# Folding masked keys into row 0 of the context, dropping the block above the diagonal from the value products, and loading the context transposed

## The chip, the cores and the metric

The kernel runs on one core of a Trainium2 chip. The metric is the device time of one execution in microseconds (us); three runs of the kernel before the change gave 1687.74, 1688.91 and 1689.20 us, median 1688.91 us.

## The reference, cut to what matters

There are 32 batches of 256 rows and 256 features, 16 heads of 64, and 32 experts, of which each row uses one.

```python
x = x + xattn(layernorm(x), ctx, ctx, Wq, Wk, Wv, Wo, bo, mask)
x = x + moe(layernorm(x), router_w, router_b, w1, b1, w2, b2)

# xattn
dots = einsum('bhid,bhjd->bhij', q @ Wq, k @ Wk) * SCALE
dots = where(mask[:, None, None, :], -finfo.max, dots)       # keys that are masked
dots = where(triu(ones, k=1), -finfo.max, dots)              # keys after the query
attn = softmax(dots, axis=-1)
out = einsum('bhij,bhjd->bhid', attn, v @ Wv) @ Wo + bo
```

If the first keys of a batch are masked, the first queries see no key at all. All their 256 scores are then the same number, and the softmax gives each of the 256 keys the weight 1/256, keys after the query included. Both kernels compute this case too; in the inputs here the mask is all False.

## The kernel before, in words

The work has two phases. The first does attention, the residual sum, the second layer norm and the choice of an expert, and writes each row into a list for its expert. The second (from about 1544 us of the profile on) runs the experts over those lists.

The first phase is a loop over the batches, and each batch is eight steps `p`, one for each pair of heads. Each engine has its own program with the same loop, and all its instructions run in written order; semaphores join them. In step `p` TensorE (PE) does, in this order: the scores of pair `p+2` (`score_pair`, into psS), the value products of pair `p-1` (`values`, into psO), the transposes of the probabilities of pair `p` (`probs_t`, into psT), in steps 1 and 5 a part of the output projection (`wo`), and then the uses of the two psR banks that the list `USES` gives for this step: projection chunks of queries, keys and values (`q0` to `q3`, `k0` to `k3`, `v0` to `v3`), the transposes of the normalised x (`xt`), of the context (`ct`) and of the second norm (`x2`), and the router's logits (`lg`). An entry (3, "ct", 1) means: in step 3, for the next batch. The banks alternate along the list (`BANK`), and a use waits until the one before it in its bank has been read.

VectorE (DVE) in a step: masks pair `p+2` and finds its minimum (`masked`), inverts the sums of pair `p+1` and normalises its probabilities (`inverse_sums`, `normalise`), takes the low half of the outputs of pair `p-1` (`lo_o`), then reads psR and does pieces of the norms and of the router. ScalarE (ACT): the exponentials of pair `p+2` (`exps`), the high half of the outputs (`hi_o`), the copy of the transposed probabilities to SBUF (`probs_out`, tile PT), and its psR reads. GpSimd (POOL): two roots (`root1`, `root2`), the bias (`add_bias`), and the scattered writes of the rows (`list_rows`). SyncE (SP) issues the loads (`step_loads`), each behind its own wait, in one order: the mask of the next batch, x of the batch after it, x of this batch again for the residual, the context of the batch after the next.

Scores are computed for three of four 128x128 blocks (the one of queries 0 to 127 and keys 128 to 255 lies above the diagonal). The value products, though, run over all four: PT holds [dead block, keys 1 x queries 1, keys 0 x queries 0, keys 0 x queries 1], and `dead_rows` fills the first with 1/256 for queries without a key.

float32 products of 64-wide heads are two instructions each; the projections are split into a high and a low part (tiles `_hi`, `_lo`), three products of each.

## Time and profile before

| | |
|---|---|
| time of the profiled execution | 1688.8 us |
| span inside it | 1687.1 us |
| median of three runs | 1688.91 us |
| PE busy | 1607.9 us (95%) |
| DVE busy | 1248.9 us (74%) |
| ACT busy | 1008.6 us (60%) |
| POOL busy | 283.9 us (17%) |
| mean granted TensorE clock | 0.986 |

The span runs from the first to the last instruction; 1.7 us lie around it. A busy share is the time in which the engine had at least one instruction under way. In a timeline row the first number is the start in us, the second how long the row lasts; "xN" is the number of instructions merged in it, and a bracket gives the engine's idle time before it and what ended that. Matmuls overlap, so the time that a group takes from the engine is read from its start to the start of the next group.

### The profile page before, as it was taken

The page shows a single profiled execution, that of the slowest core. Times are in us where ns is not written, and L with a number is a line of the kernel's source. Part 1 is how long each engine was busy: PE and PEld are TensorE (multiplying, and loading weights), DVE is VectorE, ACT ScalarE, POOL GpSimd, SP SyncE. Part 2 cuts the span into 40 slices and gives each one's busy share as a digit, 9 for nine tenths or more (in the row PEclk, how much of TensorE's full clock was granted, in tenths as well). Part 3 has the DMA queues.
Part 4 walks back from the last instruction along what each step waited for, and adds up shares of the span by engine and source line. Part 5 has one row for each costly group of instructions (what it writes and reads, how often), then busy time and mean ns, then how long its engine had stood idle before and what let it go on. Part 6 is the DMA issues. An engine that isn't in the chain of part 4 may idle for free. (4 is left out here: it accounts for less than half of the span.)

```text
span 1687.1 us, 42231 instructions
## 1 busy us (share of the span) xinstructions
PE 1607.9 (95%) x12580; PEld 1279.1 (76%) x12581; DVE 1248.9 (74%) x5313; ACT 1008.6 (60%) x3110; POOL 283.9 (17%) x377
## 2 busy tenths in 40 slices
PE   5999999999999999999999999999999999994885
PEld 4778777888777877778778778777888777873664
DVE  5677877777777778777787777878777777774663
ACT  3666666566656656656665666666566656662663
POOL 1001111111101111111011011111111111112776
PEclk9999999999999999999999999999999999997998
DMA  7740000000000000000000000000000000002761
GB/s 211 222 143 26 25 26 20 26 26 20 26 19 24 21 26 25 20 26 26 20 25 23 23 20 26 25 26 20 26 26 20 26 19 20 13 14 86 209 182 41
DMA packets 69294, 77.67 MB, mean 46 GB/s; under 512 B 10983, under 2 KB 63373, under 8 KB 69265
## 3 DMA queue, kind: packets, MB, share of 16 engines
q1 hardware_dynamic: 61010, 60.17, 12.8%
q0 software_dynamic: 7680, 16.93, 2.8%
q8 instruction: 13, 0.21, 0.1%
q10 hardware_dynamic: 576, 0.23, 0.0%
q14 instruction: 15, 0.12, 0.0%
HBM read 47.61 MB, written 33.88 MB: 48 GB/s over the span
## 5 line engine op out<-in xcount | busy, mean ns | idle before, releaser
L674 ACT ACTIVATE Sm<-Sm,mneg 128x128 f32<-128x128 f32 (+1 forms) x1024 | 455.6, 448 | 373.5 <-DVE mneg L907 372.6
L907 DVE CUSTOM_DVE_ANT_0 Sm<-psS,MK 128x128 f32<-128x128 f32 (+1 forms) x1024 | 304.4, 353 | 123.8 <-PE psS L521 114.0
L548 PE MATMUL psO<-PT,V 128*64 128x256 f32 x2048 | 277.5, 392 | 2.4 <-ACT PT L667 2.0
L521 PE MATMUL psS<-KT,QT 64*128 64x128 f32 (+1 forms) x2048 | 238.5, 351 | 4.1 <-DVE mneg L907 2.6
L532 PEld LDWEIGHTS psT<-ident,Sm 128*128 128x128 f32 x1536 | 163.7, 141 | 98.7 <-issue 98.1
L532 PE MATMUL psT<-ident,Sm 128*128 128x128 f32 x1536 | 224.6, 282 | 0.0
L548 PEld LDWEIGHTS psO<-PT,V 128*64 128x64 f32 x2048 | 124.3, 136 | 123.9 <-issue 74.6
L667 ACT ACTIVATE PT<-psT 128x768 f32<-128x768 f32 x256 | 205.7, 803 | 6.7 <-PE psT L532 2.5
L674 ACT ACTIVATION_READ_ACCUMULATOR Sm<-Sm,mneg 128x1 f32 x1024 | 195.4, 191 | 0.0
L924 DVE TENSOR_TENSOR Sm<-Sm,rinv 128x512 f32<-128x512 f32 x256 | 192.7, 753 | 0.0
L521 PEld LDWEIGHTS psS<-KT,QT 64*128 64x128 f32 x2048 | 134.9, 187 | 59.4 <-issue 44.3
L396 POOL DMA_INDIRECT lists<-stg,lrow x64 | 74.5, 1163 | 623.0 <-DVE lrow L860 613.2
L635 ACT ACTIVATE QT<-psR 128x512 f32<-128x512 f32 x128 | 76.2, 595 | 139.1 <-PE psR L447 139.1
L921 DVE SCALAR_TENSOR_TENSOR Sm<-Sm,halve,rinv 128x256 f32<-128x256 f32 x256 | 134.0, 523 | 5.8
L649 DVE COPY V<-psR 128x512 f32<-128x512 f32 x128 | 88.2, 689 | 61.7 <-PE psR L447 60.1
L447 PE MATMUL psR<-CT_hi,Wk_hi 128*128 128x256 f32 x512 | 114.8, 306 | 1.4 <-ACT QT L635 1.4
L447 PE MATMUL psR<-XT_hi,Wq_hi 128*128 128x256 f32 x512 | 106.5, 290 | 5.4 <-issue 5.4
L635 ACT ACTIVATE KT<-psR 128x512 f32<-128x512 f32 x128 | 76.3, 596 | 54.5 <-PE psR L447 54.3
L928 DVE TENSOR_TENSOR OT_lo<-psO,OT_hi 128x256 fp32r<-128x256 f32 x256 | 106.5, 416 | 1.7 <-ACT OT_hi L682 1.7
L447 PE MATMUL psR<-XT_lo,Wq_hi 128*128 128x256 f32 x512 | 103.9, 284 | 0.0
L447 PE MATMUL psR<-CT_hi,Wk_lo 128*128 128x256 f32 x512 | 103.5, 284 | 0.0
L447 PE MATMUL psR<-XT_hi,Wq_lo 128*128 128x256 f32 x512 | 103.4, 284 | 0.0
(155 smaller groups left out, 2955.5 us busy)
## 6 DMA issues: line engine op xcount, KB each, us to landing
lists<-pad SPq DMA_DIRECT2D x8, 1560.0 KB, 16.2
XS<-lists SPq DMA_DIRECT2D x48, 260.0 KB, 3.0
x_in<-in_x SPq DMA_DIRECT2D x32, 256.0 KB, 2.7
ctx_in<-in_ctx SPq DMA_DIRECT2D x32, 256.0 KB, 2.7
xr<-in_x SPq DMA_DIRECT2D x32, 256.0 KB, 2.6
W2R<-in_L_ffn_weights SPq DMA_DIRECT2D x1, 2048.0 KB
out<-Y,tok POOLq DMA_INDIRECT x96
W2R<-in_L_xattn_Wq SPq DMA_DIRECT2D x1, 1024.0 KB, 9.4
```

The costliest lines, as they stand in the source:

```text
L447: last = nc.tensor.matmul(dst, a(k), z(k), start=(n == 0), stop=(n == 3 * len(ks) - 1))
L521: last = nc.tensor.matmul(psS[:, side, o:o + (it + 1) * P], QT[rows, p, it * P:(it + 1) * P], KT[rows, p, 0:(it + 1) * P], start=True, sto ...
L532: last = nc.tensor.transpose(psT[:, side, i * P:(i + 1) * P], Sm[:, p % 4, side, src:src + P], ident[:])
L548: last = nc.tensor.matmul(psO[DH * side:DH * side + DH, 0:N], V[:, t, DH * h:DH * h + DH], PT[:, side, cols], start=(t == 0), stop=(t == 1))
L635: nc.scalar.activation(T[:, 2 * c:2 * c + 2, :].rearrange("p a n -> p (a n)"), src[:, :], ACT.Copy).then_inc(s_qk, 1)
L649: nc.vector.tensor_copy(V[:, i % 2, 512 * (i // 2):512 * (i // 2) + 512], src[:, :]).then_inc(s_v, 1)
L667: nc.scalar.activation(PT[:, :, P:512], psT[:, :, 0:384], ACT.Copy).then_inc(s_pt, 1)
L674: nc.scalar.activation(v, v, ACT.Exp, bias=mneg[:, p % 2, k:k + 1], scale=-1.0, accum_out=rsum[:, p % 2, k:k + 1]).then_inc(s_exp, 1)
L907: nc.vector.tensor_tensor_reduce(out=Sm[:, p % 4, side, cols], in0=psS[:, side, cols], in1=MK[:, cols], scale=-SCALE, scalar=3e38, op0=ALU ...
L921: nc.vector.scalar_tensor_tensor(out=v, in0=v, scalar=halve[:, 0:1], in1=of[:, :, 0:1].broadcast_to([P, 2, P]), op0=ALU.mult, op1=ALU.mult ...
L924: nc.vector.tensor_tensor(v, v, of[:, :, 1:2].broadcast_to([P, 2, N]), ALU.mult).then_inc(s_pn, 1)
L928: nc.vector.tensor_tensor(OTl[:, p, :], psO[:, 0:N], OTh[:, p, :], ALU.subtract).then_inc(s_o, 1)
```

## The change

**The context comes transposed.** The host hands the context in as features by keys, so the `ct` transposes on PE go. ScalarE takes the high part straight from the loaded tile (`hi_ctx`, step 3), and GpSimd the low part (`lo_ctx`, step 3), where VectorE did it. The second norm's transposed tile `X2T` gets a tile of its own, and the load of the context now waits for `lo_ctx`.

**Masked keys are folded into row 0 of the context.** If key 0 is masked, the sum of the context's rows 128 to 255 is added to its row 0 (`sum_ctx` on VectorE, step 0; `fold` on GpSimd, step 1, three small instructions, the first of which waits for the mask of the next batch). A query that sees none of the keys 0 to 127 then gets the other half through row 0. `dead_rows` goes. The mask tile is built otherwise (same number of elements), and queries 128 to 255 are scaled too, so that the second instruction of `normalise` is a scalar_tensor_tensor where it was a tensor_tensor, on the same 512 elements.

**The value products leave out the block above the diagonal.** The second pair of matmuls of `values` runs over 128 columns instead of 256.

**`USES` has no `ct`**, `q0` moves from step 4 to step 3, and as the list is one shorter, the banks of the entries behind it change, and `q2` at the end of a batch and `k2` at the start of the next now have the same bank.

```diff
-        USES = [(0, "k2", 0), (0, "q3", 0), (0, "xt", 1), (1, "v2", 0), (2, "k3", 0), (2, "v3", 0), (3, "ct", 1),
-                (3, "x2", -1), (4, "q0", 1), (4, "lg", -1), (4, "k0", 1), (5, "q1", 1), (6, "k1", 1), (6, "v0", 1),
+        USES = [(0, "k2", 0), (0, "q3", 0), (0, "xt", 1), (1, "v2", 0), (2, "k3", 0), (2, "v3", 0), (3, "q0", 1),
+                (3, "x2", -1), (4, "lg", -1), (4, "k0", 1), (5, "q1", 1), (6, "k1", 1), (6, "v0", 1),
                 (7, "v1", 1), (7, "q2", 1)]
...
-            sp.wait_ge(s_xt_pe, 2)
+            sp.wait_ge(s_ct, 1)
             sp.dma_start(ctx_in[:], cv[1]).then_inc(s_ctx, 16)
...
                     wait_apart(sp, s_passed, s_mkok, b + 1)
+                    wait_apart(sp, s_passed, s_fold, 3 * b + 3)
                     sp.dma_start(maskrow[:], mask[bass.ds(b + 1, 1)].rearrange("a n -> (a n)").partition_broadcast(P)
...
-                    sp.wait_ge(s_xt_pe, 2 * b + 4)
-                    if prev:
-                        wait_apart(sp, s_passed, s_lg_pe, b)
+                    wait_apart(sp, s_passed, s_ct, b + 2)
                     sp.dma_start(ctx_in[:], batch(cv, b + 2)).then_inc(s_ctx, 16)
...
+            def fold(b):
+                wait_apart(pool, s_passed, s_mask, 16 * b + 16)
+                nc.gpsimd.tensor_copy(first_masked[:], maskrow[:, 0:1]).then_inc(s_fold, 1)
+                pool.wait_ge(s_fold, 3 * b + 1)
+                wait_apart(pool, s_passed, s_csum, b + 1)
+                nc.gpsimd.tensor_scalar(folded[:], ctx_sum[:], first_masked[:, 0:1], None, ALU.mult).then_inc(s_fold, 1)
+                pool.wait_ge(s_fold, 3 * b + 2)
+                nc.gpsimd.tensor_tensor(ctx_in[:, :, 0], ctx_in[:, :, 0], folded[:], ALU.add).then_inc(s_fold, 1)
+            def lo_ctx(b):
+                wait_apart(pool, s_passed, s_ct_hi, b + 1)
+                nc.gpsimd.tensor_tensor(flat(CTl), flat(ctx_in), flat(CTh), ALU.subtract).then_inc(s_ct, 1)
...
                 for p in range(STEPS):
+                    if p == 1 and nxt:
+                        fold(b + 1)
                     if p == 2 and prev:
                         root2(b - 1)
+                    if p == 3 and nxt:
+                        lo_ctx(b + 1)
                     if p == 3:
                         add_bias(b)
...
-                for t, cols in ((0, slice(256, 512)), (1, slice(0, 256))):
+                for t, cols in ((0, slice(P, 384)), (1, slice(0, P))):
                     for side in range(2):
                         h = 2 * p + side
-                        last = nc.tensor.matmul(psO[DH * side:DH * side + DH, 0:N], V[:, t, DH * h:DH * h + DH],
+                        last = nc.tensor.matmul(psO[DH * side:DH * side + DH, t * P:N], V[:, t, DH * h:DH * h + DH],
                                                 PT[:, side, cols], start=(t == 0), stop=(t == 1))
...
+            def hi_ctx(b):
+                wait_apart(act, s_passed, s_fold, 3 * b + 3)
+                if not isinstance(b, int) or b > 0:
+                    act.wait_ge(s_v_pe, 4 * b)
+                nc.scalar.activation(flat(CTh), flat(ctx_in), ACT.Copy).then_inc(s_ct_hi, 1)
...
+            def sum_ctx(b):
+                wait_apart(dve, s_passed, s_ctx, 16 * b + 16)
...
+                nc.vector.tensor_reduce(ctx_sum[:], ctx_in[:, :, P:N], AX.X, ALU.add).then_inc(s_csum, 1)
...
-                nc.vector.tensor_tensor(v, v, of[:, :, 1:2].broadcast_to([P, 2, N]), ALU.mult).then_inc(s_pn, 1)
+                nc.vector.scalar_tensor_tensor(out=v, in0=v, scalar=halve[:, 1:2], in1=of[:, :, 1:2].broadcast_to([P, 2, N]),
+                                               op0=ALU.mult, op1=ALU.mult).then_inc(s_pn, 1)
...
-                    if p == 0:
-                        dead_rows(b)
+                    if p == 0 and nxt:
+                        sum_ctx(b + 1)
```

On PE, before the change, step 3 of a batch in the middle of the loop from the transposes of the context on, and the start of step 4 (psR is one of the two banks; `xn` is here the tile xn2 of the second norm):

```order
L438 MATMUL psR<-ident,ctx_in 128x128 [waits ctx_in_s]
L438 MATMUL psR<-ident,ctx_in 128x128 x3
L432 REGISTER_ALU
L583 ISA [waits v_ready]
L438 MATMUL psR<-ident,xn 128x128 [waits xn2_ready]
L438 MATMUL psR<-ident,xn 128x128 x3
L515 ISA
L521 MATMUL psS<-KT,QT 128x128 [waits qk_ready,scores_masked]
L521 MATMUL psS<-KT,QT 128x128
L521 MATMUL psS<-KT,QT 128x256 x2
L548 MATMUL psO<-PT,V 64x256 [waits probsT_ready,out_ready]
L548 MATMUL psO<-PT,V 64x256 x3
```

After the change, step 3 behind the transposes of the probabilities:

```order
L459 REGISTER_ALU
L474 MATMUL psR<-XT_hi,Wq_hi 128x256 [waits xt_ready,qk_ready]
L474 MATMUL psR<-XT_hi,Wq_hi 128x256
L474 MATMUL psR<-XT_lo,Wq_hi 128x256 x2
L474 MATMUL psR<-XT_hi,Wq_lo 128x256 x2
L474 MATMUL psR<-XT_hi,Wq_hi 128x256 x2
L474 MATMUL psR<-XT_lo,Wq_hi 128x256 x2
L474 MATMUL psR<-XT_hi,Wq_lo 128x256 x2
L459 REGISTER_ALU
L604 ISA [waits v_ready]
L465 MATMUL psR<-ident,xn 128x128 [waits xn2_ready]
L465 MATMUL psR<-ident,xn 128x128 x3
```

The four transposes of the context are gone, and `q0` stands in their place, ahead of the transposes of the second norm.

On PE in step 4, before the change, `q0`, the router's logits (rwT) and the start of `k0`:

```order
L447 MATMUL psR<-XT_hi,Wq_hi 128x256 [waits xt_ready]
L447 MATMUL psR<-XT_hi,Wq_hi 128x256
L447 MATMUL psR<-XT_lo,Wq_hi 128x256 x2
L447 MATMUL psR<-XT_hi,Wq_lo 128x256 x2
L447 MATMUL psR<-XT_hi,Wq_hi 128x256 x2
L447 MATMUL psR<-XT_lo,Wq_hi 128x256 x2
L447 MATMUL psR<-XT_hi,Wq_lo 128x256 x2
L488 MATMUL psR<-rwT,ctx_in 128x32 [waits x2t_ready]
L488 MATMUL psR<-rwT,ctx_in 128x32 x3
L432 ISA
L447 MATMUL psR<-CT_hi,Wk_hi 128x256 [waits xt_ready,qk_ready]
L447 MATMUL psR<-CT_hi,Wk_hi 128x256
```

After the change, the same step from the value products on:

```order
L569 MATMUL psO<-PT,V 64x256 [waits probsT_ready,out_ready]
L569 MATMUL psO<-PT,V 64x256
L569 MATMUL psO<-PT,V 64x128 x2
L550 REGISTER_ALU
L555 MATMUL psT<-ident,Sm 128x128 [waits probsT_ready,probs_normalised]
L555 MATMUL psT<-ident,Sm 128x128 x5
L459 ISA
L515 MATMUL psR<-rwT,X2T 128x32 [waits x2t_ready,qk_ready]
L515 MATMUL psR<-rwT,X2T 128x32 x3
L474 MATMUL psR<-CT_hi,Wk_hi 128x256 [waits ct_ready,x2t_ready]
L474 MATMUL psR<-CT_hi,Wk_hi 128x256
L474 MATMUL psR<-CT_lo,Wk_hi 128x256 x2
```

The value products are two instructions of 256 columns and two of 128 where there were four of 256, the logits stand right behind the transposes of the probabilities, and `k0` waits for GpSimd's `ct_ready`.

On POOL, one pass of the loop before the change (the last row writes the rows to the lists):

```order
L388 TENSOR_SCALAR var<-stg 128x2 [waits ln2_stats]
L389 ISA
L390 TENSOR_TENSOR stg<-var,minus_half 128x2 [waits rstd2_chain]
L25 ISA
L384 TENSOR_TENSOR xr<-xr,bo_b 128x256 [waits residual_in]
L384 TENSOR_TENSOR xr<-xr,bo_b 128x256
L25 ISA
L338 TENSOR_SCALAR var<-mv 128x2 [waits ln1_stats]
L339 ISA
L340 TENSOR_TENSOR rstd<-var,minus_half 128x2 [waits rstd1_chain]
L396 DMA lists<-stg,lrow 12288x260 [waits list_rows_known] x2
```

After the change, the pass up to the two additions of the bias, which follow as before:

```order
L351 CAST first_masked<-maskrow 128x1 [waits mask_in]
L352 ISA
L25 REGISTER_ALU [waits first_key_folded]
L354 TENSOR_SCALAR folded<-ctx_sum,first_masked 128x2 [waits ctx_summed]
L355 REGISTER_ALU
L356 TENSOR_TENSOR ctx_in<-ctx_in,folded 128x2 [waits first_key_folded]
L25 ISA
L411 TENSOR_SCALAR var<-stg 128x2 [waits ln2_stats]
L412 ISA
L413 TENSOR_TENSOR stg<-var,minus_half 128x2 [waits rstd2_chain]
L360 TENSOR_TENSOR CT_lo<-ctx_in,CT_hi 128x512 [waits ct_hi]
L25 ISA
```

The first wait of a pass is now the one for the mask of the next batch (CAST), the root of the second norm (`var<-stg`, `stg<-var,minus_half`) stands behind it, and the low part of the context stands ahead of the bias.

## Rows read from the trace of the kernel before

**Rows 1.** The page's line of PE: busy time, share of the span, instructions.

```profile
PE 1607.9 (95%) x12580; PEld 1279.1 (76%) x12581; DVE 1248.9 (74%) x5313; ACT 1008.6 (60%) x3110; POOL 283.9 (17%) x377
```

**Rows 2.** One batch: stretch, length, busy PE, PEld, DVE, ACT, POOL; clock, DMA.

```profile
602.38:648.97 46.59, 46.59 (x370) 37.15 (x369) 36.20 (x158) 28.72 (x92) 6.05 (x8) 1.00 0.07 20
```

**Rows 3.** Timeline of PE, steps 3 and 4 of a batch: start, length, what.

```profile
661.42 0.93 PE L521 MATMUL psS<-KT,QT 64*128 64x128 f32 x8
662.27 1.08 PE L548 MATMUL psO<-PT,V 128*64 128x256 f32 x8
663.29 0.88 PE L532 MATMUL psT<-ident,Sm 128*128 128x128 f32 x6
664.00 0.60 PE L438 MATMUL psR<-ident,ctx_in 128*128 128x128 f32 x4
664.43 0.60 PE L438 MATMUL psR<-ident,xn 128*128 128x128 f32 x4
664.97 0.93 PE L521 MATMUL psS<-KT,QT 64*128 64x128 f32 x8
...
666.84 0.88 PE L532 MATMUL psT<-ident,Sm 128*128 128x128 f32 x6
667.47 0.48 PE L447 MATMUL psR<-XT_hi,Wq_hi 128*128 128x256 f32 x2
...
668.98 0.98 PE L488 MATMUL psR<-rwT,ctx_in 128*128 128x32 f32 x8
...
671.45 0.93 PE L521 MATMUL psS<-KT,QT 64*128 64x128 f32 x8
```

**Rows 4.** Timeline of the second phase: a group of the value products' shape, 128 columns.

```profile
1591.48 0.66 PE L1207 MATMUL psR<-XHT,W 128*64 128x128 f32 x8
```

**Rows 5.** Timeline of ACT in the step of rows 3.

```profile
664.95 0.59 ACT L639 ACTIVATE CT_hi<-psR 128x512 fp32r<-128x512 f32 x1
...
666.30 0.59 ACT L642 ACTIVATE ctx_in<-psR 128x512 f32<-128x512 f32 x1
```

**Rows 6.** Groups of instructions on DVE: busy, mean ns of one, idle before.

```profile
L924 DVE TENSOR_TENSOR Sm<-Sm,rinv 128x512 f32<-128x512 f32 x256 | 192.7, 753 | 0.0
...
L653 DVE TENSOR_TENSOR CT_lo<-psR,CT_hi 128x512 fp32r<-128x512 f32 x32 | 22.1, 691 | 4.0 <-ACT CT_hi L639 2.2
...
L1107 DVE SCALAR_TENSOR_TENSOR Y<-psS,XS 128x512 f32<-128x512 f32 x24 | 16.6, 692 | 23.6 <-PE psS L1217 23.6
...
L884 DVE TENSOR_REDUCE firstk<-mtmp 128x1 f32<-128x256 f16 x32 | 13.5, 420 | 1.1
```

**Rows 7.** Timeline of POOL: the two additions of the bias, beside DVE's step 2.

```profile
658.97 1.61 POOL L384 TENSOR_TENSOR xr<-xr,bo_b 128x256 f32<-128x256 f32 x2
```

**Rows 8.** Timeline of DVE: normalise in step 2 and in step 3.

```profile
659.91 1.23 DVE L924 TENSOR_TENSOR Sm<-Sm,rinv 128x512 f32<-128x512 f32 x1
...
664.49 0.69 DVE L924 TENSOR_TENSOR Sm<-Sm,rinv 128x512 f32<-128x512 f32 x1
```

**Rows 9.** Timeline of SP: the lists are cleared, then the mask of batch 2.

```profile
59.52 31.02 SPq L327 DMA_DIRECT2D lists<-pad  x8
90.98 4.62 SPq L306 DMA_DIRECT2D maskrow<-in_mask_BxS_bf  x1
```

**Rows 10.** The mask's tile from 85 to 105 us: from issue to landing.

```profile
DMA to landing us min/median/max: 11.9/11.9/11.9
```

**Rows 11.** Timeline of POOL, DVE and PE in batch 1: the second norm.

```profile
98.65 0.71 POOL L390 TENSOR_TENSOR stg<-var,minus_half 128x2 f32<-128x2 f32 x1
...
102.63 0.73 DVE L767 TENSOR_SCALAR xn<-stg 128x256 f32<-128x256 f32 x2
...
104.94 0.60 PE L438 MATMUL psR<-ident,xn 128*128 128x128 f32 x4
```

**Rows 12.** Timeline of PE at the start: `k0` of batch 0.

```profile
21.86 0.79 PE L447 MATMUL psR<-CT_hi,Wk_hi 128*128 128x256 f32 x2 [0.69 <-ACT QT L635]
```

**Rows 13.** Timeline of PE in the last batch: value products of a late step.

```profile
1515.00 1.08 PE L548 MATMUL psO<-PT,V 128*64 128x256 f32 x8 [0.99 <-ACT PT L667]
```

More of the change, by code:

```diff
@@ L88, in attention_moe @@
         x_in = sb("x_in", [P, TT, D])
-        ctx_in = sb("ctx_in", [P, TT, D])
-        X2T = ctx_in[:, :, :]
+        ctx_in = sb("ctx_in", [P, KD, N])
+        X2T = sb("X2T", [P, KD, N])
         xn = sb("xn", [P, TT, D])
@@ L191, in attention_moe @@
         s_hv = sem("halve_chain")
-        s_dead = sem("dead_rows")
+        s_csum = sem("ctx_summed")
+        s_fold = sem("first_key_folded")
+        s_ct_hi = sem("ct_hi")
+        s_ct = sem("ct_ready")
         s_eid = sem("expert_ids")
@@ L347, in _ @@
             root1(0)
+            fold(0)
             nc.gpsimd.memset(causal[:], 0.0).then_inc(s_const, 1)
@@ L371, in _ @@
                                     channel_multiplier=1).then_inc(s_const, 1)
-            nc.gpsimd.affine_select(out=causal[:, P:P + N], in_=causal[:, P:P + N], pattern=[[-1, N]],
-                                    compare_op=ALU.is_ge, fill=MASKED, base=P,
+            nc.gpsimd.affine_select(out=causal[:, N:N + P], in_=causal[:, N:N + P], pattern=[[-1, P]],
+                                    compare_op=ALU.is_ge, fill=2 * MASKED, base=0,
                                     channel_multiplier=1).then_inc(s_const, 1)
+            lo_ctx(0)
             nc.gpsimd.memset(pad[:], 0.0).then_inc(s_pad, 1)
@@ L455, in qk_chunk @@
                 if c == 0:
-                    pe.wait_ge(s_xt, 2 * b + 1 + (w == "k"))
+                    pe.wait_ge(s_ct if w == "k" else s_xt, b + 1)
                 for i in range(2):
@@ L584, in iteration @@
                             transposes(dst, xn2).then_inc(s_x2t_pe, 1)
-                        elif name == "xt":
+                        else:
                             xt(b + off, dst)
-                        else:
-                            ct(b + off, dst)
             pe.wait_ge(s_ident, 3)
@@ L598, in _ @@
                     pe.wait_ge(s_wlo, "qkv".index(name[0]) + 1)
-                if name in ("xt", "ct"):
-                    (xt if name == "xt" else ct)(0, psR[BANK[name]])
+                if name == "xt":
+                    xt(0, psR[BANK[name]])
                 elif name[0] == "v":
@@ L636, in act_read @@
                                      ).then_inc(s_qk, 1)
-            elif name in ("xt", "ct"):
-                nc.scalar.wait_ge(s_xt_pe, 2 * b + (name == "ct") + 1)
-                nc.scalar.activation(flat(XTh if name == "xt" else CTh), src[:, :], ACT.Copy).then_inc(s_xt_hi, 1)
+            elif name == "xt":
+                nc.scalar.wait_ge(s_xt_pe, b + 1)
+                nc.scalar.activation(flat(XTh), src[:, :], ACT.Copy).then_inc(s_xt_hi, 1)
             elif name == "x2":
@@ L693, in iteration @@
                     probs_out(b, p, not prev and p == 0)
+                    if p == 3 and nxt:
+                        hi_ctx(b + 1)
                     reads = [(name, b + off) for at, name, off in USES if at == p and exists(name, prev, nxt)]
@@ L707, in _ @@
                 act.dma_start(b1_in[:, half, :], b1).then_inc(s_small, 16)
-            for name in ("xt", "ct"):
-                act_read(name, 0, psR[BANK[name]])
+            act_read("xt", 0, psR[BANK["xt"]])
+            hi_ctx(0)
             for step in ("q", "k", "v", "q0", "k0", "o", "q1", "k1", "q2"):
@@ L889, in halve_of @@
                 dve.wait_ge(s_mk, b + 1)
-                nc.vector.tensor_scalar(halve[:, 1:2], iota_p[:], firstk[:, 0:1], -0.5, ALU.is_lt, ALU.mult
+                nc.vector.tensor_scalar(dead_half[:], iota_p[:], firstk[:, 0:1], -0.5, ALU.is_lt, ALU.mult
                                         ).then_inc(s_hv, 1)
                 dve.wait_ge(s_hv, b + 1)
-                nc.vector.tensor_scalar(halve[:, 0:1], halve[:, 1:2], 1.0, None, ALU.add).then_inc(s_halve, 1)
-            def dead_rows(b):
-                for side in range(2):
-                    last = nc.vector.tensor_scalar(PT[:, side, 0:P], iota_j[:, 0:P], firstk[:, 0:1], 1.0 / N,
-                                                   ALU.is_lt, ALU.mult)
-                last.then_inc(s_dead, 1)
+                nc.vector.tensor_scalar(halve[:], dead_half[:], 1.0, None, ALU.add).then_inc(s_halve, 1)
             def masked(b, p, side):
@@ L975, in _ @@
             apply1(0)
-            for name in ("xt", "ct"):
-                dve_read(name, 0, psR[BANK[name]])
+            sum_ctx(0)
+            dve_read("xt", 0, psR[BANK["xt"]])
             dve.wait_ge(s_const, 16)
@@ L1257 @@
     for name in _INS:
-        a = np.ascontiguousarray(inputs[name])
+        a = inputs[name]
+        if name == "ctx_1024":
+            a = np.swapaxes(a, 1, 2)
+        a = np.ascontiguousarray(a)
         arrays[f"in_{name}"] = a
```

50 lines of the change are left out of this document (26 added, 24 removed).

## The prediction

> **What bounds the kernel now.** I first read the page's busy line, then one batch cut out by its times, then the timeline of PE. PE is busy for 95% of the span [rows 1]. Inside the loop there is nothing left: a batch takes 46.59 us, PE is busy for all of them at the full clock, DVE for 36.20, ACT for 28.72 and POOL for 6.05 [rows 2]. So what PE no longer has to do comes off the time, as long as nobody else gets in its way, and the chance of that must be looked for step by step: the steps are uneven. Step 3 is PE's shortest (661.42 to 664.97, 3.55 us), step 4 takes 6.48 us [rows 3].
>
> **What the change takes from PE.** First, the value products. A group of eight instructions of 256 columns on 64-wide weights lasts 1.08 us [rows 3]; the second phase has a group of the same form, eight on 64-wide weights, with 128 columns, and it lasts 0.66 us [rows 4]. That is 0.0525 us for each instruction cut by 128 columns, and four are cut for each pair: 0.21 us. There are 256 pairs. In the last steps of the last batch, PE waits for ACT before its value products [rows 13], and a shorter group gives nothing there; I leave out five. 251 x 0.21 = 52.7 us. The bounds: the row for 128 columns is of the same form but in a stretch where PE idles, and the worst neighbour is the 128-column transpose on 128-wide weights, four of which take 0.43 us (664.00 to 664.43 [rows 3]), 0.108 each. Over eight value instructions PE now spends 1.02 us (662.27 to 663.29), 0.128 each; at 0.108 for each short one a pair would save 0.08 us, and if their pace hangs on the weights alone, nothing. I take the row of the same form.
>
> The Trainium skill (TensorE: Matmul & The Clock Gate, Back-to-back issue gap) says that in a stream of weight loads and matmuls the spacing is set by both, some 81 ns at 128 columns. The second phase's group does not bear that out for 64-wide weights: 0.66 us for eight leaves no room for eight times 81 ns and the tail of the last. By the page's figures (81 ns at 128 columns, 262 cycles or 109 ns at 256) four instructions would save about 0.11 us a pair, an estimate, and the kernel would end near 1651 us.
>
> Second, the transposes of the context. They begin at 664.00 and those of the norm at 664.43, 0.43 us. They also come late behind the transposes of the probabilities: 663.29 to 664.00 is 0.71 us, where the same group ahead of `q0` takes 0.63 (666.84 to 667.47) [rows 3]. After the change `q0` stands there in step 3 as well. 0.51 us x 31 batches = 15.8 us.
>
> Third, the start. `k0` of batch 0 waits 0.69 us for ACT to empty the bank that `q0` had [rows 12], and the weight load behind that wait adds some 0.3; in the new list the two have different banks. 1.0 us.
>
> **What it adds, and who hides it.** DVE loses the low part of the context (0.69 us) and the two `dead_rows`; it gains the sum over 2x128 elements, about the 0.42 us of the 256-element reduction, and its second normalise instruction changes form. A scalar_tensor_tensor on 512 elements takes 0.692 us from PSUM, a tensor_tensor on 512 from PSUM 0.691 [rows 6], so I take 0.05 us more a pair and bound it by 0 and 0.2. DVE stays near 36 us in a batch which becomes 46.59 - 8 x 0.21 - 0.51 = 44.4 us. Hidden, but for the last batch, where DVE and ACT set the pace: 8 x 0.05 = 0.4 us. Without that cover 0.05 us a pair would be 13 us.
>
> POOL takes over the low part of the context. Two additions of 256 elements take 1.61 us [rows 7], so 512 elements take about that. While those additions run, DVE's normalise takes 1.23 us instead of 0.69 [rows 7, 8]. They ran in step 2; behind `lo_ctx`, which waits for ACT in step 3, they run in steps 3 and 4, so about 1 us of slowing moves from step 2 to step 4 and about as much is new. The Trainium skill (SBUF — State Buffer, Who interferes with whom) has this as a rule: a DVE instruction with two SBUF inputs contends with a GpSimd one that reads SBUF. The trace agrees (1.23 against 0.69 us).
>
> Now the chain in steps 3 and 4, from the start of step 3. PE: scores 0.85, values 0.81, probabilities 0.63, `q0` 1.51, the norm's transposes 0.54; step 4 begins at 4.3. ACT reached the high part of the context 3.5 us into the step (664.95 [rows 5]), and reaches it at the same point now; POOL has the low part 2.1 to 2.5 us later, at about 6.0. PE wants it for `k0`, which stands behind another 2.3 us and the logits (668.98 is 1.51 behind 667.47, and they last to about 669.83, 0.85): 4.3 + 2.3 + 0.85 = 7.4. Slack 1.4 us, if PE is not held up. The logits lose their cover: they stood behind `q0` and now come right after the transposes of the probabilities, at 6.6. They want X2T, which ACT took 4.9 us into step 3 (666.30) and writes in 0.59 [rows 5]; with ACT also reading `q0` in step 3 I put its end at 6.0. Slack 0.6 us, the smallest I find. DVE must have `lo_o` of step 4 ready before PE's values of step 5, near 9.8, and is done by 9 even with both slowings. So I cost all of this at nothing, and one lost slack at 31 times what is missing.
>
> **One wait that is not hidden.** `fold` stands first in POOL's pass and waits for the mask of the next batch. In the loop that mask has been there for many steps. In batch 1 it has not: SP issues it behind the clearing of the lists, at 90.98 us [rows 9], and it lands 11.9 us later, at 102.9 [rows 10]. Before, only step 5 wanted it. Now the root of the second norm stands behind `fold` on POOL, DVE's `xn2` behind the root, and PE's transposes of it behind DVE. The clearing starts about 0.5 us later (its SP queue now waits for `lo_ctx` of batch 1, not for PE), so the mask lands near 103.4. Three small instructions of `fold` and the root, 0.71 for its longer one [rows 11], about 1.7 in all, then DVE's 0.73: PE can start at 105.9. It would be there at 104.94 [rows 11], less 3.6 gained so far (1.0 at the start, 0.51, ten pairs of 0.21), less 0.51 and 0.21 in this step, plus 1.51 for `q0`: 102.1. That is 3.8 us of standing. Late next are DVE's masks of pair 5 and its `lo_o`, for which PE waits again: DVE does masks, inverse, normalise and `lo_o` in some 2.9 us from 105.9, PE wants the last 1.4 us after its transposes; then X2T from ACT. I add 2.2 for these: 6.0 us in all, once. Bounds: 0, if the mask lands earlier, and 9, if the clock drops to its lower level after the stand.
>
> **Sum**, against the profiled execution's own time of 1688.8 us: -52.7 - 15.8 - 1.0 + 0.4 + 6.0 = -63.1, so 1625.7. That execution lies 0.1 us from the median of 1688.91. I predict 1626 us.
>
> **The rivals.**
> A. Short value products hardly run faster. At 0.08 us saved a pair the time is 1626 + 52.7 - 20 = 1659, at nothing saved 1678. For it: the 128-column transposes at 0.108. Against it: the group of the same form [rows 4]. The page's 81 ns ends near 1651, short of both.
> B. Another engine takes over in steps 3 and 4, as their slack of 0.6 us is my weakest number: late X2T, or a late low part of the context behind a slower POOL. A missing 0.5 to 1.5 us a batch gives 15 to 47 us: 1641 to 1672. For it: ACT has two reads and an SBUF copy in one step. Against it: DVE's and ACT's busy times leave 8 and 15 us a batch.
> C. The mask's wait in batch 1 is covered after all: 1620.
> D. Slower: POOL's `lo_ctx`, queued between waits on ACT and the bias, makes `k0` late in every batch. It must eat the slack of 1.4 us and then the 2.2 us that a batch gains: the low part would have to come 3.6 us later than I think, about 5.5 us instead of 2. At 6 us it gives 1688.8 + 15 = 1704. Nothing in rows 7 and 8 (slowing by less than a factor of two) reaches that.
>
> **Chances and range.** Forecast 0.70 with C in its range at another 0.08 (own range 1617 to 1634), A 0.08, of which the page's rule has 0.03, B 0.11, D 0.03. To leave out no more than 2 in 10, the range goes from 1614 (a start and a wait better than thought) to 1650, which takes in the lower third of B. A measurement tells about 0.2% (3.4 us) from no change. Every case but D is faster by more, so faster 0.95; same 0.02, slower 0.03.
>
> **What would show it.** Right: a batch of about 44.4 us with PE busy throughout; the value products' group near 0.87 us; step 3 near 4.3 and step 4 near 4.8 us; one wait of POOL for the mask between 92 and 103.4 us, and one of PE for `xn2` of about 4 us in batch 1. Wrong: PE idle ahead of `k0` or the logits in each batch (B or D), or values starting 1.01 us ahead of the transposes as now (A).

## The result and the profile after

The changed kernel takes 1629.14 us (median of 8 runs, 1625.87 to 1631.49), the kernel before 1688.66 us (8 runs): ratio 0.9644, 95% interval 0.9634 to 0.9655. The profiled execution took 1628.23 us, its span 1626.4 us, 60.7 us less than before.

The page's busy line of the changed kernel, as in [rows 1]:

```profile
PE 1543.1 (95%) x12452; PEld 1264.2 (78%) x12453; DVE 1215.4 (75%) x5249; ACT 994.6 (61%) x3110; POOL 332.6 (20%) x505
```

PE lost 64.8 us of busy time. One batch, from the router's rank matmuls in one batch to those in the next, with the columns of [rows 2]:

```profile
609.03:653.62 44.59, 44.59 (x367) 36.70 (x366) 34.93 (x156) 28.28 (x91) 7.30 (x12) 1.00 0.08 24
```

A batch takes 44.59 us where it took 46.59, and PE still counts as busy throughout. Steps 3 and 4 on PE, as in [rows 3] (start, length, what):

```profile
637.81 0.93 PE L544 MATMUL psS<-KT,QT 64*128 64x128 f32 x8
638.66 0.87 PE L569 MATMUL psO<-PT,V 128*64 128x256 f32 x8
639.46 0.88 PE L555 MATMUL psT<-ident,Sm 128*128 128x128 f32 x6
...
641.62 0.60 PE L465 MATMUL psR<-ident,xn 128*128 128x128 f32 x4
642.15 0.93 PE L544 MATMUL psS<-KT,QT 64*128 64x128 f32 x8
643.00 0.87 PE L569 MATMUL psO<-PT,V 128*64 128x256 f32 x8
643.81 0.88 PE L555 MATMUL psT<-ident,Sm 128*128 128x128 f32 x6
644.52 0.98 PE L515 MATMUL psR<-rwT,X2T 128*128 128x32 f32 x8
...
646.94 0.93 PE L544 MATMUL psS<-KT,QT 64*128 64x128 f32 x8
```

The value products last 0.87 us instead of 1.08 and hold PE 0.80 us (638.66 to 639.46), where the group before held it 1.02. Step 3 takes 4.34 us, step 4 takes 4.79, and nothing waits. The logits come 0.71 us behind the transposes of the probabilities. ACT and POOL in that stretch:

```profile
641.34 0.62 ACT L707 ACTIVATE CT_hi<-ctx_in 128x512 fp32r<-128x512 f32 x1
...
642.14 1.27 POOL L360 TENSOR_TENSOR CT_lo<-ctx_in,CT_hi 128x512 fp32r<-128x512 f32 x1 [6.56 <-ACT CT_hi L707]
...
643.21 0.58 ACT L661 ACTIVATE X2T<-psR 128x512 f32<-128x512 f32 x1
...
643.37 1.42 POOL L407 TENSOR_TENSOR xr<-xr,bo_b 128x256 f32<-128x256 f32 x2
```

X2T is done at 643.8, 0.7 us ahead of the logits; the low part of the context at 643.4, 1.9 us ahead of `k0` (645.33).

Step 0 is the place that the prediction left out. In a row of PE, ACT or DVE the bracket is the idle time before it:

```profile
619.84 0.93 PE L544 MATMUL psS<-KT,QT 64*128 64x128 f32 x8
...
622.29 0.29 DVE L937 CUSTOM_DVE_ANT_0 Sm<-psS,MK 128x128 f32<-128x128 f32 x1 [0.21 <-issue]
...
622.62 0.40 ACT L692 ACTIVATE Sm<-Sm,mneg 128x128 f32<-128x128 f32 x1 [2.08 <-DVE mneg L937]
...
624.47 0.60 ACT L654 ACTIVATE KT<-psR 128x512 f32<-128x512 f32 x1
...
624.85 0.40 PE L474 MATMUL psR<-XT_hi,Wq_lo 128*128 128x256 f32 x2
...
625.21 0.66 PE L465 MATMUL psR<-ident,xn 128*128 128x128 f32 x4
625.79 0.93 PE L544 MATMUL psS<-KT,QT 64*128 64x128 f32 x8
```

The transposes of x (625.21) last 0.66 us instead of 0.60 and start 0.12 us late: they want the bank of `k2`, which ACT reads (the copy to KT) from 624.47 to 625.07. ACT comes to it late because it waited 2.08 us for DVE's masks, which start 2.45 us behind PE's scores. No idle time stands on PE's rows; the 0.17 us show only in starts and ends.

In the kernel before, the same stretch:

```profile
642.99 0.93 PE L521 MATMUL psS<-KT,QT 64*128 64x128 f32 x8
...
647.34 0.59 ACT L635 ACTIVATE KT<-psR 128x512 f32<-128x512 f32 x1
...
648.44 0.60 PE L438 MATMUL psR<-ident,xn 128*128 128x128 f32 x4
```

The copy began 4.35 us behind the scores and ended 0.51 us ahead of the transposes. Now it begins 4.63 us behind them, and PE wants the bank 0.2 us sooner: the 0.51 us are used up.

In batch 1, the rows of POOL, DVE and PE:

```profile
101.75 0.18 POOL L351 CAST first_masked<-maskrow 128x1 f32<-128x1 uint8 x1 [38.79 <-DMA maskrow<-in_mask_BxS_bf]
...
103.64 0.73 DVE L801 TENSOR_SCALAR xn<-stg 128x256 f32<-128x256 f32 x2 [6.89 <-POOL stg L413]
104.43 1.12 PE L465 MATMUL psR<-ident,xn 128*128 128x128 f32 x4 [4.50 <-DVE xn L801]
```

```profile
105.54 1.65 PE L544 MATMUL psS<-KT,QT 64*128 64x128 f32 x8
107.14 1.55 PE L569 MATMUL psO<-PT,V 128*64 128x256 f32 x8
108.62 0.97 PE L555 MATMUL psT<-ident,Sm 128*128 128x128 f32 x6
```

PE stands idle for 4.50 us. The three groups behind that run at about half speed: the transposes take 1.12 us instead of 0.60, the scores 1.65 instead of 0.93, the value products 1.55 instead of 0.87. The transposes of the probabilities are nearly back at full speed (0.97).

In the last batch, where PE waits for ACT's copy of the probabilities (PT), after the change and, the last row, before it (the row ahead of that one is [rows 13], 1515.00):

```profile
1454.34 0.87 PE L569 MATMUL psO<-PT,V 128*64 128x256 f32 x8 [0.99 <-ACT PT L685]
...
1457.01 0.87 PE L569 MATMUL psO<-PT,V 128*64 128x256 f32 x8 [0.99 <-ACT PT L685]
```

```profile
1517.88 1.08 PE L548 MATMUL psO<-PT,V 128*64 128x256 f32 x8 [0.99 <-ACT PT L667]
```

The wait is 0.99 us in both, and the groups start 2.67 us apart where they started 2.88: the shorter group gives its whole 0.21 us here too.

Where the 60.7 us lie, with the working of the prediction split the same way (times of the kernel before, then after; a boundary is the start of the scores of step 1):

| stretch | forecast | measured |
|---|---|---|
| start, to the first scores (34.51 to 32.97) | -1.0 | -1.5 |
| batch 0, up to step 1 of batch 1 (54.96 to 50.97) | -2.2 | -4.0 |
| 30 batches, up to step 1 of batch 31 (1397.74 to 1343.62), without what the next line adds | -65.7 (2.19 each) | -60.5 (2.02 each) |
| batch 1, the wait for the mask, net (46.98 to 51.40 us, with 2.0 gained inside) | +6.0 | +6.4 |
| last batch, to the second phase (56.77 to 55.80) | -0.2 | -1.0 |
| sum | -63.1 | -60.6 |

The last 0.1 us lies in the second phase.

### The profile page after: what moved, and what is told of

It is laid out like the page before. It is cut to its first block and busy times, and to the rows that moved or that the text cites. A ratio compares the mean times of both kernels' runs of the same rounds, so it can differ in the third digit from the quotient of the medians.

```text
span 1626.4 us, 42357 instructions
## 1 busy us (share of the span) xinstructions
PE 1543.1 (95%) x12452; PEld 1264.2 (78%) x12453; DVE 1215.4 (75%) x5249; ACT 994.6 (61%) x3110; POOL 332.6 (20%) x505
## 3 DMA queue, kind: packets, MB, share of 16 engines
q1 hardware_dynamic: 61010, 60.17, 13.3%
## 5 line engine op out<-in xcount | busy, mean ns | idle before, releaser
L569 PE MATMUL psO<-PT,V 128*64 128x256 f32 (+1 forms) x2048 | 223.7, 339 | 2.4 <-ACT PT L685 2.0
L954 DVE SCALAR_TENSOR_TENSOR Sm<-Sm,halve,rinv 128x512 f32<-128x512 f32 x256 | 193.0, 754 | 0.0
L419 POOL DMA_INDIRECT lists<-stg,lrow x64 | 68.0, 1062 | 588.7 <-DVE lrow L894 578.9
L951 DVE SCALAR_TENSOR_TENSOR Sm<-Sm,halve,rinv 128x256 f32<-128x256 f32 x256 | 124.6, 487 | 5.8
L1094 POOL DMA_INDIRECT out<-Y,tok x96 | 93.9, 979 | 46.6 <-issue 26.7
L474 PE MATMUL psR<-CT_hi,Wk_lo 128*128 128x256 f32 x512 | 103.4, 284 | 0.0
L474 PE MATMUL psR<-CT_lo,Wk_hi 128*128 128x256 f32 x512 | 103.3, 284 | 0.0
```

The lines of the kernel that those rows point to most:

```text
L474: last = nc.tensor.matmul(dst, a(k), z(k), start=(n == 0), stop=(n == 3 * len(ks) - 1))
L569: last = nc.tensor.matmul(psO[DH * side:DH * side + DH, t * P:N], V[:, t, DH * h:DH * h + DH], PT[:, side, cols], start=(t == 0), stop=(t ...
L951: nc.vector.scalar_tensor_tensor(out=v, in0=v, scalar=halve[:, 0:1], in1=of[:, :, 0:1].broadcast_to([P, 2, P]), op0=ALU.mult, op1=ALU.mult ...
L954: nc.vector.scalar_tensor_tensor(out=v, in0=v, scalar=halve[:, 1:2], in1=of[:, :, 1:2].broadcast_to([P, 2, N]), op0=ALU.mult, op1=ALU.mult ...
L1094: nc.gpsimd.indirect_dma_start(out_rows, bass.IndirectOffsetOnAxis(ap=tok[u][:, t:t + 1], axis=0), Y[u][:, t, :], None, bounds_check=last_ ...
```

## The experiments

The kernel before took 1688.1 to 1689.1 us (medians) beside these; ratios are to it. One of its 16 runs beside experiments 1 to 4 took 1706.71 us, and their intervals are wider for it. "Under the change" means less than 1629.14 us.

**1. The value products alone.** The kernel before with the two edits of the value products alone. For a batch whose first keys are masked, its output lacks the share of keys 128 to 255; no key is masked in these inputs.

```diff
-                for t, cols in ((0, slice(256, 512)), (1, slice(0, 256))):
+                for t, cols in ((0, slice(256, 512)), (1, slice(P, 256))):
...
-                        last = nc.tensor.matmul(psO[DH * side:DH * side + DH, 0:N], V[:, t, DH * h:DH * h + DH],
+                        last = nc.tensor.matmul(psO[DH * side:DH * side + DH, t * P:N], V[:, t, DH * h:DH * h + DH],
```

> The kernel before with one edit: the second pair of value products runs over 128 columns, so the block above the diagonal is left out (for a batch whose first keys are masked the output would lack that share; no key is masked in these inputs). My theory (the saving is PE's, 0.21 us for each of 251 pairs): 1689 - 54 = 1635 us, with the value group starting 0.80 us ahead of the transposes instead of 1.02. Rival A (short products hardly faster): 1669 or more. Rival B (another engine takes over when PE gets shorter steps, step 3 of only 3.34 us above all): 1640 to 1660, with PE idle ahead of a group in step 3 or 4.

1639.54 us (1638.57 to 1640.66, 4 runs), ratio 0.9697 (0.9654 to 0.9741): -49.5 us of the 59.5. The theory had 54 us and 1635, 4.5 us too much. A batch takes 45.03 us, 1.56 less; eight pairs at 0.215 would be 1.72. The rest, 5 us in 30 batches, is the same late start ahead of the scores, in step 0 and not in step 3 or 4, where rival B had it:

```profile
627.27 0.59 ACT L635 ACTIVATE KT<-psR 128x512 f32<-128x512 f32 x1
...
628.00 0.66 PE L438 MATMUL psR<-ident,xn 128*128 128x128 f32 x4
...
628.59 0.93 PE L521 MATMUL psS<-KT,QT 64*128 64x128 f32 x8
```

So the loss in step 0 belongs to the shorter value products, not to the context's new way or the longer `normalise`.

**2. Everything but the value products.** The changed kernel with value products of 256 columns throughout and a zero block in PT.

```diff
-                for t, cols in ((0, slice(P, 384)), (1, slice(0, P))):
+                for t, cols in ((0, slice(256, 512)), (1, slice(0, 256))):
...
-                        last = nc.tensor.matmul(psO[DH * side:DH * side + DH, t * P:N], V[:, t, DH * h:DH * h + DH],
+                        last = nc.tensor.matmul(psO[DH * side:DH * side + DH, 0:N], V[:, t, DH * h:DH * h + DH],
```

> The changed kernel with the full value products put back, over a block of zeros that is written once. My theory: the two parts of the change add up, so this gives back 0.21 us for 251 pairs, 1629 + 54 = 1683 us, and what is left to the other parts is 6 us (15.8 + 1.5 gained, about 6.4 lost in batch 1, some us lost at the transposes of x). Rival (the parts need each other, as q0 in step 3 only pays with shorter steps): less than 1678 or more than 1688.

1677.73 us (1675.11 to 1682.21, 9 runs), ratio 0.9924 (0.9902 to 0.9946): -11.3 us. The batch is 46.12 us, 0.47 less, near the 0.43 of the context's transposes, and the transposes of x last 0.60 us, as they did before the change:

```profile
648.93 0.60 PE L466 MATMUL psR<-ident,xn 128*128 128x128 f32 x4
650.31 1.08 PE L570 MATMUL psO<-PT,V 128*64 128x256 f32 x8
651.33 0.88 PE L556 MATMUL psT<-ident,Sm 128*128 128x128 f32 x6
```

The two halves sum to 60.8 us, the whole change to 59.5. The time is 5 us below the 1683 of the theory and just inside the rival's "less than 1678": full value products cost 1.53 us a batch here (46.12 against 44.59) and not 1.72, because they also take away the wait in step 0. That is the part in which the two halves are not independent. Rival A of the prediction is out, by experiment 1 above all.

**3. The mask of batch 2 early**, after two of the eight clearings.

```diff
...
+                if i == 1:
+                    mask_load(1)
+            step_loads(1, True, True, True, False)
-            with sp.Fori(1, B - 2) as b:
+            with sp.Fori(2, B - 2) as b:
```

> The changed kernel with the load of the mask for batch 2 issued after two of the eight clearings of the lists instead of behind all eight. Theory: GpSimd's fold of batch 2 then finds its mask there, PE's wait of 4.5 us for xn2 in batch 1 and the slow clock behind it go, 6.4 us: 1629 - 6.4 = 1622.7 us, and the spread between runs gets smaller, because what happens to the clock in batch 1 differs from run to run. Rival: the wait goes to the next thing that is behind the clearings (x of batch 3, or the residual's x for GpSimd) and less than 3 us come off.

1623.0 us (1619.92 to 1624.0, 6 runs), ratio 0.9597 (0.9564 to 0.9631), 6.1 under the change. PE in batch 1 has no bracket and runs at full speed:

```profile
101.02 0.60 PE L474 MATMUL psR<-ident,xn 128*128 128x128 f32 x4
101.55 0.93 PE L553 MATMUL psS<-KT,QT 64*128 64x128 f32 x8
102.41 0.87 PE L578 MATMUL psO<-PT,V 128*64 128x256 f32 x8
```

A wait did move, as the rival had it, but to a place where it is hidden: POOL waits 1.84 us for the residual's x ahead of the bias. That the runs would lie closer together does not show (4.1 us from lowest to highest in 6 runs, 5.6 in 8).

**4. The transposes of x in step 1**, so that `k2`'s bank has time.

```diff
-        USES = [(0, "k2", 0), (0, "q3", 0), (0, "xt", 1), (1, "v2", 0), (2, "k3", 0), (2, "v3", 0), (3, "q0", 1),
+        USES = [(0, "k2", 0), (0, "q3", 0), (1, "xt", 1), (1, "v2", 0), (2, "k3", 0), (2, "v3", 0), (3, "q0", 1),
```

> The changed kernel with the transposes of x (xt) in step 1 instead of at the end of step 0, same banks. Theory: the 0.17 us that they lose in each batch is PE waiting for ScalarE to empty the bank of k2, which has just ended; with the output projection in between, the wait goes: 30 x 0.17 = 5 us, 1624 us. Rival: the wait was of another kind (xn, or the start of a group behind a semaphore) and stays: 1629; or ScalarE, which now waits for xt between its two pairs of exponentials in step 1, is late for step 2: slower than 1629.

1625.58 us (1623.63 to 1626.63, 6 runs), ratio 0.9615 (0.9581 to 0.9648), 3.6 under the change, where 5 were expected. The batch is 44.41 us (610.60 to 655.01) and the transposes 0.60: the wait is worth 0.18 us a batch, 5.4 us in 30. Of that, 1.8 us do not show in the median. In the profiled execution PE stands idle for 4.62 us in batch 1, and a fourth group, the transposes of the probabilities, runs at half speed as well (1.54 us); with the logits behind it that is about 0.8 us of it.

**5. Experiments 3 and 4 together.**

> The changed kernel with both edits that were tried apart: the mask of batch 2 is loaded after two of the eight clearings of the lists, and the transposes of x go into step 1. Theory: the two take different waits away (one stand in batch 1, and 0.1 to 0.2 us at the start of every batch), so the gains add: 1629 less 6.1 less 3.6 to 5.4 is 1618 to 1619.5 us, a batch of 44.4 us, and no stand in batch 1. Rival: in the kernel with the transposes moved, the stand in batch 1 had grown, and part of what either gave was the same time, so together they give no more than the better one: about 1622 to 1623 us.

1617.67 us (1615.96 to 1618.65, 5 runs), ratio 0.9574 (0.9561 to 0.9587): 11.5 under the change, where the two apart give 9.7. The gains add, and the 1.8 us that did not show in experiment 4 are there (a batch is 44.41 us again).

**6. The longer form of `normalise` undone.**

```diff
-                nc.vector.scalar_tensor_tensor(out=v, in0=v, scalar=halve[:, 1:2], in1=of[:, :, 1:2].broadcast_to([P, 2, N]),
-                                               op0=ALU.mult, op1=ALU.mult).then_inc(s_pn, 1)
+                nc.vector.tensor_tensor(v, v, of[:, :, 1:2].broadcast_to([P, 2, N]), ALU.mult).then_inc(s_pn, 1)
```

> The changed kernel with the second instruction of the normalise as the plain tensor_tensor it was before; what is left out is the scaling of queries 128 to 255 by one over 256 or 1, which is 1 for all of them in these inputs. Theory: VectorE's longer form (0.75 against 0.69 us undisturbed) is part of what makes it late in the last steps, so that the read of k2's bank comes 0.1 to 0.2 us after the transposes of x want it; without it a third to all of that goes, 0.06 to 0.12 us in each of 31 batches, and the time is 1625 to 1627 us. Rival: the lateness has other causes, the form is hidden behind TensorE in every batch, and only the last batch gives 0.4 us: 1628.7 us.

```profile
L954 DVE TENSOR_TENSOR Sm<-Sm,rinv 128x512 f32<-128x512 f32 x256 | 176.3, 689 | 0.0
```

1628.75 us (1627.09 to 1630.79, 5 runs), ratio 0.9644 (0.9631 to 0.9657). The form costs 65 ns a pair (754 against 689), all hidden; the batch is 44.53 us and the transposes of x still last 0.65. The theory for this run fell, its rival held.

**7 and 8. The low part of the context two and three times over**, which measures the slack that rival D needed gone. The added line and its wait as in experiment 7; experiment 8 has them twice:

```diff
+                nc.gpsimd.tensor_tensor(flat(CTl), flat(ctx_in), flat(CTh), ALU.subtract).then_inc(s_again, 1)
+                pool.wait_ge(s_again, 1 * b + 1)
```

> The changed kernel with GpSimd's low part of the context done twice, each behind the end of the last, so that it is 1.3 to 1.5 us later. Theory: the low part was there 1.9 us ahead of TensorE's use of it (done at 643.4, k0 at 645.3), so a second one fits in and the time stays within 2 us of 1629. Rival: the slack is smaller than the records say, or the later additions of the bias slow VectorE where it hurts: 0.2 to 0.5 us a batch, 1635 to 1645 us.

> The changed kernel with GpSimd's low part of the context done three times one behind the other, 2.6 to 3.0 us later in all. Theory: that is 0.7 to 1.1 us over the slack of 1.9, so TensorE waits that long ahead of k0 in each of 31 batches: 22 to 34 us, 1651 to 1663 us, and the wait names the low part of the context. If the slack is as I first put it (1.4 us) it is 1.2 to 1.6 us a batch, 1666 to 1679 us. Rival: TensorE catches up in the steps behind, as its later waits shrink, and half or less of it is left: below 1645 us.

Twice: 1631.60 us (1630.7 to 1632.29, 4 runs), ratio 0.9658 (0.9643 to 0.9673), 2.5 over the change and 0.6 over what was expected, with a batch of 44.59 us to the hundredth. What it costs lies ahead of batch 2: the clearing of the lists starts 3.6 us later in its profile (62.26 against 58.69), and with it comes the mask. Three times: 1664.64 us (1662.01 to 1666.49, 4 runs), ratio 0.985 (0.9835 to 0.9865), a batch of 45.60 us (628.82 to 674.42):

```profile
616.32 1.27 POOL L361 TENSOR_TENSOR CT_lo<-ctx_in,CT_hi 128x512 fp32r<-128x512 f32 x1 [6.56 <-ACT CT_hi L712]
617.67 1.28 POOL L363 TENSOR_TENSOR CT_lo<-ctx_in,CT_hi 128x512 fp32r<-128x512 f32 x1
619.03 1.36 POOL L365 TENSOR_TENSOR CT_lo<-ctx_in,CT_hi 128x512 fp32r<-128x512 f32 x1
...
620.53 0.48 PE L479 MATMUL psR<-CT_hi,Wk_hi 128*128 128x256 f32 x2 [0.86 <-POOL CT_lo L365]
```

The low part is done 2.80 us later (620.39 instead of 617.59) and PE waits 0.86, so the slack was 1.94 us, as the rows of the changed kernel had it; I had put it at 1.4. Once it is gone, each batch pays in full, 1.01 us for 0.86 of idle time. That is 30.3 of the 35.5 us. The total is 1.6 us above the expected range, and what is above the 30.3 lies ahead of batch 2 again, as PE waits 1.71 us for the low part in batch 0 and the mask is later still.

**9. A piece of the router (`rows_next`) from step 7 to the end of step 6**, to relieve DVE ahead of step 0.

```diff
-                      (6, 4): (tiles_next,), (7, 0): (rows_next,), (7, 1): (rows_gap,), (7, 2): (rows_near,),
+                      (6, 4): (tiles_next, rows_next), (7, 1): (rows_gap,), (7, 2): (rows_near,),
```

> The changed kernel with one piece of the router on VectorE (rows_next, three small instructions, some 0.5 us) at the end of step 6 instead of the start of step 7. In the changed kernel the masks of the first pair of step 0 start 2.45 us after TensorE began its scores, where it was 2.16 before the change; ScalarE stood 2.08 us for them, and so read k2's bank 0.1 to 0.2 us late for the transposes of x. Theory: what makes VectorE late there is the chain of the router's pieces in step 7, which is as long as before while the steps of TensorE are 0.2 us shorter. With 0.5 us less of it, the wait ahead of the transposes of x goes: a batch of 44.41 instead of 44.59 us, and 1623.5 to 1624.5 us. Rival: VectorE is as late when it comes out of step 6, so the same time is only spent earlier, and the wait stays: 1628 to 1630 us.

1632.89 us (1631.21 to 1634.02, 5 runs), ratio 0.967 (0.9657 to 0.9684): 3.8 us slower than the change, the batch 44.66 us. The theory fell. The rival has the mechanism, that the same time is only spent earlier, but its range ended at 1630: the batch of 44.66 us explains 2.1 of the 3.8 us, and the rest stays open. In the changed kernel DVE's timeline has no idle time from 614.65 up to the masks of step 0 (622.29) but for 0.21 us, and the edit stayed inside that stretch. The rows of the changed kernel at both of its pauses:

```profile
610.38 0.29 DVE L937 CUSTOM_DVE_ANT_0 Sm<-psS,MK 128x128 f32<-128x128 f32 x1 [2.32 <-PE psS L544]
...
614.65 0.69 DVE L668 COPY V<-psR 128x512 f32<-128x512 f32 x1 [1.00 <-PE psR L474]
```

**10. The bias ahead of the low part**, as POOL had it before.

```diff
+                    if p == 3:
+                        add_bias(b)
                     if p == 3 and nxt:
                         lo_ctx(b + 1)
-                    if p == 3:
-                        add_bias(b)
```

> The changed kernel with the two additions of the bias ahead of GpSimd's low part of the context in step 3, so that they run in step 2 as before the change. Theory: they overlap VectorE's normalise there again, which then takes about 1.25 instead of 0.75 us in one step of eight, so its mean goes from 754 to 815 to 825 ns; the low part of the context waits for ScalarE and comes no later; all of it is hidden behind TensorE, and the time stays within 1.5 us of 1629. Rival: the slowed normalise makes TensorE wait for the probabilities, as its steps are 0.2 us shorter now: 0.1 to 0.5 us in each batch, 1632 to 1645 us.

1629.35 us (1626.82 to 1632.04, 5 runs), ratio 0.9646 (0.9633 to 0.966): no change. The slowing of `normalise` in step 2 is back (its mean is 807 ns, a little under the 815 to 825 expected), and hidden:

```profile
639.09 1.61 POOL L407 TENSOR_TENSOR xr<-xr,bo_b 128x256 f32<-128x256 f32 x2
...
640.03 1.23 DVE L954 SCALAR_TENSOR_TENSOR Sm<-Sm,halve,rinv 128x512 f32<-128x512 f32 x1
```

**11. The norm of x (`apply1`, 0.73 us) from step 6 to step 5**, across DVE's pauses.

```diff
-                    if p == 6 and more:
+                    if p == 5 and more:
                         apply1(b + 2)
```

> The changed kernel with VectorE's first norm of the batch after the next (apply1, two instructions, 0.73 us together) at the end of step 5 instead of step 6. In the changed kernel VectorE stands 2.32 us at the end of step 5 and 1.00 us in step 6, and then works without a pause until the masks of step 0's scores; there it begins 2.45 us behind TensorE's scores. The run with a piece of the router moved within that stretch did nothing. Theory: what counts is VectorE's whole work between its last pause and step 0, and this edit takes 0.6 us of it across the pause: the masks start 1.85 to 2.0 us behind the scores, ScalarE reads k2's bank in time, the wait ahead of the transposes of x goes, a batch takes 44.41 instead of 44.59 us, and the time is 1623 to 1624.5 us. Rival: the lateness is ScalarE's own, from its place behind the copy of the transposed probabilities; the wait stays and the time is 1628 to 1630 us.

1623.61 us (1622.06 to 1627.45, 5 runs), ratio 0.9617 (0.9604 to 0.963), 5.5 under the change; the batch is 44.42 us (605.30 to 649.72). PE's scores, DVE's masks, ACT's copy of `k2` and the transposes of x:

```profile
616.11 0.93 PE L544 MATMUL psS<-KT,QT 64*128 64x128 f32 x8
...
617.92 0.29 DVE L937 CUSTOM_DVE_ANT_0 Sm<-psS,MK 128x128 f32<-128x128 f32 x1 [0.21 <-issue]
618.25 0.40 ACT L692 ACTIVATE Sm<-Sm,mneg 128x128 f32<-128x128 f32 x1 [1.44 <-DVE mneg L937]
...
620.12 0.60 ACT L654 ACTIVATE KT<-psR 128x512 f32<-128x512 f32 x1
...
621.36 0.60 PE L465 MATMUL psR<-ident,xn 128*128 128x128 f32 x4
```

The masks start 1.81 us behind the scores instead of 2.45, the copy has 0.64 us to spare, and the wait is gone.

**12. Experiments 3 and 11 together.**

> The edit of e11_apply1_in_5 together with the early load of the mask of batch 2 (after two of the eight clearings). Theory: as with the transposes of x moved to step 1, the two gains add: 1629 less 6.1 less 5 is about 1617.7 us, a batch of 44.41 us, no stand in batch 1. Rival: apply1 in step 5 does nothing, and this is the kernel with the early mask alone: 1623 us.

1615.14 us (1614.7 to 1617.17, 5 runs), ratio 0.9566 (0.9553 to 0.958): the fastest, 14.0 us under the change where the two apart give 11.6. The other 2.4 us are not shown to come from the edits. The start up to the first scores is the same in ten of these kernels (the change and experiments 2 to 6 and 9 to 12; 2 only clears one more tile), and in their profiles the first scores lie between 32.12 and 33.58 us; and the granted clock in the microseconds behind them was down in some executions and not in others (the changed kernel, then this one):

```profile
36.00:39.00 3.00, 1.70 (x11) 0.94 (x9) 2.44 (x11) 1.99 (x10) 0.00 (x0) 0.70 1.14 188
```

```profile
36.00:39.00 3.00, 2.00 (x18) 1.61 (x19) 2.96 (x18) 2.48 (x12) 0.00 (x0) 1.00 1.12 188
```

## Why the prediction came out as it did

- **What bounds the kernel.** PE's own work: right. What left PE in the loop came off the time, but for 0.17 us a batch.
- **Value products, -52.7.** 0.21 us a pair was measured at 0.215 (1.02 to 0.805). The row of the same form from the second phase was the right one, the 128-column transposes (0.08 a pair) were not. Leaving out five pairs of the last batch was wrong: there the groups lie on the way from PE to ACT and back, the wait ahead of each stays at 0.99 us, and each still gives its 0.21. By the spacing of 81 ns in the Trainium skill (TensorE: Matmul & The Clock Gate, Back-to-back issue gap) I had estimated 1651 us; the measurement decides against it for these 64-wide groups.
- **Context's transposes, -15.8.** Mis-sized: 0.43 us a batch, 13.3 in 31. The other 0.08 was a slow follow-up of the transposes of the probabilities that I put down to `ct`; now the logits stand there, 0.71 us behind (643.81 to 644.52). What follows in step 3 is `q0`, but the same pause moved to step 4 and stays in the batch.
- **Start, -1.0.** It gave 1.5 at the first scores. The wait at `k0` is gone and gives 0.9 of them (`k0` starts 2.70 us behind `q0`, it was 3.58); the other 0.6 is less than what the ten kernels with this start differ by (1.5 us). In batch 0 I missed that `k0` waited for `q0`'s bank there too, 0.69 us of idle time in the trace of before (at 63.87), about 1 us with what hangs on it. Some 0.9 more is luck: the granted clock came back earlier in this execution. In the ten kernels none, one or two of the first three scores groups ran at 1.65 us.
- **Adds that are hidden.** Steps 3 and 4 ran as forecast, 4.34 and 4.79 us for 4.3 and 4.8, with slacks of 0.7 us (the logits) and 1.9 (the low part) where I had 0.6 and 1.4. `normalise` costs 0.065 us more for my 0.05. The low part of the context takes 1.27 us, not 1.61. That the contention between POOL and DVE would grow was wrong: the additions of the bias went where DVE waits for scores, and the 256 second normalises now average 754 ns with a median of 746. Experiment 10 brings them back (807) at no cost. The rule in the Trainium skill (SBUF — State Buffer, Who interferes with whom) held where the two met, 1.23 us, but in the loop of the changed kernel they no longer meet.
- **Nothing lost in the other steps: the step that failed.** I followed the chain through steps 3 and 4 alone and took the rest of the batch as covered. In step 0 a cover was used up: PE's steps became 0.2 us shorter, DVE's chain of steps 6 and 7 did not, and the copy of `k2`, which had 0.51 us to spare before, came 0.1 to 0.2 us late. It costs 5 us. Experiments 1 and 2 show which edit brings it, 4 and 11 what removes it, 6 and 9 what does not.
- **The mask's wait, +6.0.** 6.4 by the trace, 6.1 by experiment 3. Its make-up was off: 4.5 us of standing idle where I had 3.8, and behind it no wait for DVE's masks or for X2T, but 2.1 us of low clock (5.0 us for work that takes 2.9), which I had only as a bound. The clearing started 0.8 us earlier and not 0.5 later, so the mask was there at 101.75 us and not at 103.4, and PE wanted it at 99.9, not at 102.1. That such different parts add up to nearly the forecast sum is luck.
- **Last batch.** It gave 1.0 us where I had 0.2. The eight shorter value groups give their 1.7 us in full. Against that stand 0.3 us, as PE waits longer for DVE's `lo_o` ahead of the value products in step 4 (0.38 us at 1443.79), and 0.5 us at the transposes of the second norm, which ran at the lower granted clock in this execution (1.11 us against 0.66). For `normalise` I had 0.4 us; experiment 6 gives 0.4, which is less than the scatter of its runs.

The misses are -0.5, -1.8 and -0.8 us on one side, +5.2 (0.17 in each of 30 batches) and +0.4 on the other: 2.5 us in all. In the batch of 44.59 us, 2.19 became 2.00: 0.17 went in step 0 and 0.08 at the context's transposes, and the value products gave 0.04 more, which leaves 0.02 over. The forecast of 1626 us lies 3 us from the median because these misses have opposite signs, and in part by luck.

## What to carry to other kernels

When every step of the bounding engine gets shorter, the slack of each handover in the loop shrinks with it: look for the tightest one in all steps, and count the other engine's work from its last pause on, since moving a piece inside a stretch without a pause gained nothing (experiment 9) and moving it across one took the wait away (experiment 11). Price a shorter instruction from a group of the same form, wherever in the program it runs. An engine that waits for another in turns can still gain from shorter work, if that work lies on the chain between them, as in the last batch. A new wait at the head of an engine's pass holds up all that stands behind it: the mask came as late before the change (102.9 us), when only step 5 wanted it.
